# A fused embedding-interaction tower: one lookup moved a wide tile earlier, a fourth id slot, a zero fill on another engine, a new order of lookups and Gram halves

## The edit

The zero fill of the first three chunks of `w1` (128 x 1536) goes from GpSimd, where it stood ahead of the first gather, to VectorE. The id slots go from three to four. The ninth looked-up feature is looked up from the second wide tile on (before: from the third), so that it is gathered for four tiles instead of eight. In the first lookup phase with Gram halves, two more lookup halves go to the places between and after the Gram halves of the second tile, where before there was no lookup.

```diff
--- before.py
+++ after.py
@@ -18,10 +18,10 @@
 
 SETS = ((12, 22, 19, 20, 2), (8, 17, 26, 24))
 LOOKED_UP = SETS[0] + SETS[1]
-
-EXTRA_FROM = 2
 EXTRA = len(SETS[0]) - 1
-GATHERED = [f for f in range(1, F) if f not in LOOKED_UP or f == LOOKED_UP[EXTRA]]
+
+FROM = {EXTRA: 1}
+GATHERED = [f for f in range(1, F) if f not in LOOKED_UP or LOOKED_UP.index(f) in FROM]
 ROW = {f: n for n, f in enumerate(GATHERED)}
 GROUP = 4
 PARTS = 2
@@ -39,16 +39,22 @@
     return runs
 
 
-GROUPS_WITH = evenly_spaced(GATHERED, GROUP)
-GROUPS_WITHOUT = evenly_spaced([f for f in GATHERED if f != LOOKED_UP[EXTRA]], GROUP)
-NG = len(GROUPS_WITH)
-assert len(GROUPS_WITHOUT) == NG
 NL = len(LOOKED_UP)
 
 
+def looked_up_in(q):
+    return [n for n in range(NL) if q >= FROM.get(n, 0)]
+
+
 def groups_of(i):
 
-    return GROUPS_WITH if i < 2 * EXTRA_FROM else GROUPS_WITHOUT
+    looked_up = [LOOKED_UP[n] for n in looked_up_in(i // 2)]
+    return evenly_spaced([f for f in GATHERED if f not in looked_up], GROUP)
+
+
+NG = len(groups_of(0))
+LAST_FROM = max(FROM.values())
+assert all(len(groups_of(2 * q)) == NG for q in range(LAST_FROM + 1))
 
 
 def gathers_until(i, g):
@@ -56,12 +62,8 @@
     return sum(len(groups_of(j)[g]) for j in range(i + 1))
 
 
-def looked_up_in(q):
-    return [n for n in range(NL) if n != EXTRA or q >= EXTRA_FROM]
-
-
-
-TABLE_ORDER = looked_up_in(0) + ([EXTRA] if EXTRA_FROM > 0 else [])
+
+TABLE_ORDER = looked_up_in(0) + sorted(FROM, key=lambda n: (FROM[n], n))
 FIRST = [0, len(SETS[0]), NL]
 SET_OF = [0] * len(SETS[0]) + [1] * len(SETS[1])
 
@@ -80,7 +82,7 @@
 PAIR = 2 * P
 WIDE = 2 * PAIR
 SLOTS = 4
-WIDE_SLOTS = 3
+WIDE_SLOTS = 4
 BUILT = 3
 RUNS = 3
 RUN = -(-WIDE // RUNS)
@@ -124,7 +126,7 @@
     SMALL_SLOTS = F * P // (VCHUNKS * P)
     LANDINGS = SMALL_SLOTS + 3
     EMBT_UNTIL = LANDINGS - 2
-    assert SMALL_SLOTS == 3 and EMBT_UNTIL >= NL0 - len(SETS[1]) and NL0 < NL <= 3 * SMALL_SLOTS
+    assert SMALL_SLOTS == 3 and EMBT_UNTIL >= len([n for n in looked_up_in(0) if n < len(SETS[0])]) and NL0 < NL <= 3 * SMALL_SLOTS
     assert VCHUNKS % 2 == 0
     PACKED = 16 * len(TRIPLES)
 
@@ -242,7 +244,7 @@
             return 2 * NUMBER[q, n] + half
 
 
-        BY_ACT = [3, 7, 11] + [h for q in range(1, NWIDE) for h in ([2 * NUMBER[q, EXTRA]] if q >= EXTRA_FROM else []) + [2 * NUMBER[q, NL - 1]]]
+        BY_ACT = [3, 7, 11] + [h for q in range(1, NWIDE) for h in ([2 * NUMBER[q, EXTRA]] if q >= FROM[EXTRA] else []) + [2 * NUMBER[q, NL - 1]]]
 
         def builds_by_dve(h):
 
@@ -250,7 +252,7 @@
 
         def first_turns(t):
 
-            return [(p, g) for p in range(2) for g in range(NG) if (1, NL0 - 4)[p] + g // 2 == t]
+            return [(p, g) for p in range(2) for g in range(NG) if (1, EMBT_UNTIL)[p] + g // 2 == t]
 
         block = ctx.enter_context(nc.Block())
 
@@ -348,7 +350,6 @@
 
             pool.iota(row_number_i[:], pattern=[[1, VCHUNKS]], base=0, channel_multiplier=VCHUNKS).then_inc(numbers_made, 1)
 
-            pool.memset(w1[:, 0:CHUNKS, :], 0.0).then_inc(w1_zero, 1)
 
 
             def gather(i, p, slot, groups, first=False):
@@ -368,7 +369,7 @@
                 gather(0, p, p, groups_of(0), True)
             for p in range(2):
                 gather(1, p, 2 + p, groups_of(1))
-            for first, end in ((1, EXTRA_FROM), (EXTRA_FROM, NPAIR_TILES // 2)):
+            for first, end in ((1, LAST_FROM), (LAST_FROM, NPAIR_TILES // 2)):
                 if first < end:
                     with pool.Fori(first, end) as d:
                         for e in range(2):
@@ -384,7 +385,7 @@
 
             def look_up(q, n, half, first=False):
                 number = NUMBER[q, n]
-                if half == 0 and (first or (q, n) == (EXTRA_FROM, EXTRA)):
+                if half == 0 and (first or q == FROM.get(n)):
                     pe.wait_ge(low_cast, TABLE_ORDER.index(n) + 1)
                 h = built(q, n, half)
                 if h in BY_ACT:
@@ -433,11 +434,12 @@
                     for h in range(HALVES):
                         grams(i - 1, 0, h, True)
                         look_up(q, *halves[h])
-                for m in range(max(len(halves), NG)):
+                ahead = HALVES if first else 0
+                for m in range(max(len(halves) - ahead, NG)):
                     if k == 0 and m < HALVES:
                         grams(i - 1, 1, m)
-                    if m < len(halves) and not (first and m < HALVES):
-                        look_up(q, *halves[m])
+                    if m + ahead < len(halves):
+                        look_up(q, *halves[m + ahead])
                     if k != 0 and m < HALVES:
                         grams(i - 1, 1, m)
                     if m < NG:
@@ -561,6 +563,7 @@
 
             dve.wait_ge(numbers_made, 1)
             dve.tensor_copy(row_number[:], row_number_i[:]).then_inc(numbers_ready, 1)
+            dve.memset(w1[:, 0:CHUNKS, :], 0.0).then_inc(w1_zero, 1)
             dve.wait_ge(numbers_ready, 1)
             for t, n in enumerate(looked_up_in(0)):
                 build_onehot(0, n, 0, True)
@@ -637,7 +640,7 @@
                     act.copy(staged[0][:, n, :], bank[:]).then_inc(looked_staged, 1)
                 else:
                     place = act.copy(embT[:, :, LOOKED_UP[n]], bank[:, 0:PAIR])
-                    if n == NL - 1:
+                    if n == max(looked_up_in(q)):
                         place.then_inc(lookup_placed, 1)
                     act.copy(staged[1][:, n - FIRST[1], :], bank[:, PAIR:WIDE]).then_inc(looked_staged, 1)
                 if number + WIDE_SLOTS < len(LOOKUPS):
@@ -646,7 +649,7 @@
             def place_lookups(q, b, k):
                 act.wait_ge(looked_staged, NUMBER[q, max(n for n in looked_up_in(q) if SET_OF[n] == k)] + 1)
                 for n, features in PLACES[k]:
-                    if n not in looked_up_in(q):
+                    if FIRST[k] + n not in looked_up_in(q):
                         continue
                     step = features[1] - features[0] if len(features) > 1 else 1
                     at = PAIR * b if k == 0 else 0
@@ -748,7 +751,7 @@
                                 if n == EARLY:
                                     place_lookups(ahead, 1, 1)
                                 stage_lookup(q, n)
-                                if n == EXTRA - 2 and q >= EXTRA_FROM:
+                                if n == EXTRA - 2 and q >= FROM[EXTRA]:
                                     build_onehot(built(q, EXTRA, 0))
 
             for h in range(HALVES):
```

## The computation

```python
e = jnp.stack([tbl_0[ids[:, 0]], ..., tbl_25[ids[:, 25]]], axis=1)
all_emb = jnp.concatenate([r_bottom_output[:, None, :], e], axis=1)     # 2048 x 27 x 128
gram = jnp.einsum('bfd,bgd->bfg', all_emb, all_emb)
z = gram[:, _TRIU_I, _TRIU_J]                                           # 351 values each
h = jnp.concatenate([z, r_bottom_output], axis=1)
h = jnp.maximum(h @ W_top1 + b_top1, 0.0)     # 479 x 512
h = jnp.maximum(h @ W_top2 + b_top2, 0.0)     # 512 x 256
y = h @ W_top3                                # 256 x 1
```

## Baseline

| quantity | value |
|---|---|
| median of 3 runs | 382.35 us (382.03 to 386.68) |
| the profiled execution, its span | 381.69 us, 379.8 us |
| TensorE matmul busy | 326.6 us, 86% of the span |
| GpSimd busy | 271.5 us, 71% |
| VectorE, ScalarE busy | 222.1 us (58%), 187.0 us (49%) |
| indirect gathers, line 362 | 280, mean 956 ns, 85.7 us idle between them |
| lookup matmuls, line 399 | 544, mean 419 ns, 147.3 us busy |
| DMA engines busy, first 40 us | 0.96 of the time |
| DMA engines busy, 80 to 280 us | 0.36 to 0.40 |

### One profiled run, no edit

The page is one execution under the profiler, slowest core; times in us unless marked ns, Lnnn a source line. Parts: engine busy times, 40 slices in busy tenths (PEclk is TensorE's granted clock), DMA queues, the critical chain, the costliest instruction groups (busy, mean ns, idle before and its releaser), DMA issues.

```text
span 379.8 us, 12565 instructions
## 1 busy us (share of the span) xinstructions
PE 326.6 (86%) x5388; PEld 259.1 (68%) x5388; DVE 222.1 (58%) x364; ACT 187.0 (49%) x321; POOL 271.5 (71%) x291
## 2 busy tenths in 40 slices
PE   0697597788999999798999999998999989849887
PEld 0475475566787778586886778686777778538676
DVE  4798699178484929199293938488384902121240
ACT  1488673264343854356333864375344854453322
POOL 7778777777777777777777777777777777777410
PEclk9999989969999999899999999999999999977999
DMA  6999836225322542334422542254422412322200
GB/s 167 249 205 241 212 93 153 77 70 154 81 76 67 132 114 66 80 85 125 113 69 75 128 110 68 77 123 100 101 74 69 104 52 69 78 73 57 57 24 5
DMA packets 32537, 38.66 MB, mean 102 GB/s; under 512 B 9790, under 2 KB 26387, under 8 KB 32481
## 3 DMA queue, kind: packets, MB, share of 16 engines
q0 software_dynamic: 9056, 18.42, 19.4%
q10 hardware_dynamic: 14148, 10.03, 11.6%
q1 hardware_dynamic: 9277, 9.39, 9.7%
HBM read 34.71 MB, written 0.01 MB: 91 GB/s over the span
## 4 chain that ended last, share of the span: by engine, by line
PE 47%; POOL 13%; DVE 11%; issue 9%; DMA 9%; ACT 7%; SPq 2%; ACTq 1%; POOLq 0%; DVEq 0%
PE looked_ps L399 15%; POOL rows L362 13%; PE mlp_ps L457 11%; PE gram_ps L425 10%; DVE onehot L540 9%; PE mlp_ps L485 6%; PE turned L411 5%; DMA ids_wide<-ids_looked 4%; DMA gram<-tbl 3%; ACT onehot L667 3%; PE mlp_ps L495 2%; SPq L330 2%; ACT onehot L670 2%; ACT gram L262 1%; DVE embT L272 1%
## 5 line engine op out<-in xcount | busy, mean ns | idle before, releaser
L362 POOL DMA_INDIRECT rows<-tbl,ids_now x280 | 267.8, 956 | 85.7 <-issue 82.6
L399 PE MATMUL looked_ps<-onehot,parts 125*128 125x512 f32 x544 | 147.3, 419 | 25.7 <-DVE parts L559 16.2
L540 DVE TENSOR_SCALAR onehot<-ids_wide,row_number 128x513 fp32r<-128x513 int32 x240 | 161.7, 737 | 10.0 <-DMA ids_wide<-ids_looked 9.5
L399 PEld LDWEIGHTS looked_ps<-onehot,parts 125*128 125x128 f32 x544 | 103.0, 198 | 53.3 <-issue 15.1
L272 DVE COPY embT<-turned 128x256 f32<-128x256 f32 (+2 forms) x84 | 48.6, 587 | 127.8 <-PE turned L411 127.8
L262 ACT COPY gram<-gram_ps 27x432 f32<-27x432 f32 x124 | 63.3, 510 | 66.9 <-PE gram_ps L425 57.5
L425 PE MATMUL gram_ps<-embT 128*27 128x27 f32 x4096 | 60.0, 196 | 18.1 <-issue 12.5
L425 PEld LDWEIGHTS gram_ps<-embT 128*27 128x27 f32 x4096 | 48.8, 107 | 35.2 <-issue 29.5
L411 PE MATMUL turned<-identity,rows 128*128 128x128 f32 x280 | 48.4, 284 | 7.0 <-DMA rows<-tbl,ids_now 6.3
L457 PE MATMUL mlp_ps<-z,w 126*128 126x256 f32 (+1 forms) x204 | 47.1, 369 | 0.0
L411 PEld LDWEIGHTS turned<-identity,rows 128*128 128x128 f32 x280 | 34.8, 143 | 17.6 <-DMA rows<-tbl,ids_now 8.3
(11 more groups left out here) (33 smaller groups left out, 80.7 us busy)
## 6 DMA issues: line engine op xcount, KB each, us to landing
ids_wide<-ids_looked ACTq DMA_DIRECT2D x32, 256.5 KB
rows<-tbl,ids_now POOLq DMA_INDIRECT x280
gram<-tbl SPq DMA_DIRECT2D x4, 448.0 KB
bottom<-bottomT SPq DMA_DIRECT2D x8, 128.0 KB
gram<-tbl ACTq DMA_DIRECT2D x2, 448.0 KB
embT<-tbl SPq DMA_DIRECT2D x2, 448.0 KB
z<-gram SPq DMA_DIRECT2D x16, 39.0 KB
z<-gram SPq DMA_DIRECT2D x15, 34.5 KB
```

The source lines that it names most:

```text
L362: pool.indirect_dma_start(rows[p][:, ROW[f], :], None, tables[f - 1], bass.IndirectOffsetOnAxis(ap=ids_now[:, slot, f - 1:f], axis=0),).th ...
L399: mm = pe.matmul(looked_ps[number % 2][:], parts[0:VROWS, n, part, HALF_CHUNKS * half + c, :], onehot[built(q, n, half) % BUILT][0:VROWS, ...
L540: ins = dve.tensor_scalar(onehot[h % BUILT][:, c, :], ids_wide[:, number % WIDE_SLOTS, :, 0:RUN], row_number[:, k:k + 1], None, ALU.is_equal)
```

## A guess before measuring

TensorE, not the almost tied GpSimd (376.3 us alone), was taken to bound the kernel: 4.2 (lookups) - 0.4 (transposes) - 3 (hidden) - 1.5 (id slot) - 2 (rows) = -2.7 us, forecast 379.6 us, range 376.0 to 383.0 us.

## On the chip

Change in run time: +5.0%.

The changed kernel took 401.62 us (median of 6 runs, 397.48 to 402.32) against 382.15 us of the kernel before: ratio 1.0497, 95% interval 1.0442 to 1.0551, 5% slower. The profiled execution took 397.48 us with a span of 395.7 us; it is the fastest of the six, so its distances to the kernel before are some 4 us smaller than those of the medians.

The account below looks back on a forecast made before the run.

Parts of the forecast that it names:

- the two lookups put into it hide some 3 us: TensorE, 71.21 to 80.76 us (two Gram halves, two transposed groups): 9.6 us for about 5 us of work; lookups there hide 3 us.
- The strongest way to a slower time: Lookups between Gram halves only wait for one-hots, DMA queues give nothing back, 4.2 us arrive whole, partly absorbed by 2 us: 385 us.
- GpSimd loses four gathers: GpSimd's back-to-back gathers: 276 of 280 remain, at 1.26 us each, 5.0 us less.
- 1 us for the zero fill: GpSimd, ahead of the first gather: 1 us of the 1.37 us fill gained, since first ids must still land.
- the forecast 6 us: On GpSimd alone, fewer gathers and the moved zero fill would end the kernel 6 us earlier, at 376.3 us.
- not GpSimd, sets the time: After the change TensorE, ending 2.7 us earlier, sets the kernel's time instead of GpSimd.
- The added lookup, 4.2 us: TensorE gains two lookup halves of 2.12 us, 4.2 us more work.
- The 2 us of waiting for rows: TensorE, after about 287 us, waits for gathered rows, once for 2.01 us; counted as 2 us gained.
- The fourth id slot, 1.5 us: An id load starts earlier; the 12.00 us load lies on the chain, DMA engines 96% busy: 1.5 us gained.

## Afterwards

### Why the prediction was wrong

The main cause of the measured 401.62 us against 382.15 us is the new order of TensorE's work in the first lookup phase. It moved each lookup two places forward against the transposes, while VectorE kept building each one-hot behind the placement of a transposed group, and so every lookup came to depend on the transpose just ahead of it. With the old order put back and all the rest of the change kept, the kernel took 381.02 us; with the new order alone put into the kernel before it took 399.34 us. Letting VectorE build the one-hot ahead of the placement, with nothing else altered, brought the changed kernel to 387.70 us.

- **The step that failed: the sum gave the new order only a gain, "the two lookups put into it hide some 3 us", and put the waits that the order makes at nothing.** The place of the gain was right, its size uncertain. The stretch from the first of the two Gram halves to the end of the second transposed group grew from 9.90 us (71.21 to 81.11 us) to 11.01 us (70.50 to 81.51 us) with two lookups of together 4.3 us in it, so 3.2 us were hidden. Against the kernel with the old order and all the rest of the change, where the stretch took 8.22 us (71.08 to 79.30 us), only 1.5 us were. (The end of the second group in the kernel before, in the changed kernel, and in the one with the old order:)

```profile
80.21 0.90 PE L411 MATMUL turned<-identity,rows 128*128 128x128 f32 x3
```

```profile
81.02 0.49 PE L412 MATMUL turned<-identity,rows 128*128 128x128 f32 x3
```

```profile
78.40 0.90 PE L412 MATMUL turned<-identity,rows 128*128 128x128 f32 x3
```

  What the sum left out came behind that stretch. All later lookups had moved forward too, and the four rounds that followed, from one lookup to the next, took 5.75, 5.74, 7.36 and 7.39 us. TensorE waited 14.7 us ahead of six lookups (0.89 + 3.27 + 3.27 + 3.40 + 3.18 + 0.73), against 0.87 us with the old order and 2.25 us in the kernel before, and four lookups at a lower granted clock took 3.52, 3.78, 3.78 and 2.79 us instead of 2.12 us, 5.4 us more. The phase grew by 19.6 us where the forecast had about 1 us (4.2 us for the lookups less the 3 us hidden).
- **The strongest way to a slower time named the right place and the wrong size.** It said that the moved lookups would "only wait for their one-hots", and priced this, with nothing gained from the DMA queues, at 385 us: as gains that do not come. A wait that comes back in every round had not been counted. The number of one-hots built ahead (three) less the number of halves that TensorE moved forward (two) would have shown it: one is left, so each lookup hangs on the transpose just ahead of it.
- **"GpSimd loses four gathers", 5.0 us less, and 1 us for the zero fill.** The gathers fell from 280 to 276, but the first still began at 3.53 us (3.52 before): it waited for its ids, as the line below shows, so moving the 1.37 us zero fill started no gather earlier. In the changed kernel GpSimd then waited 15.6 us for transposes in all (3.0 us before) and issued its last gather at 355.9 us, later than before (355.4 us). With the old order it was at 349.1 us, 6.3 us earlier; this is close to the forecast 6 us, but not by the way that was forecast, as the 1 us for the zero fill did not come. That kernel measured only 1.4 us less than the kernel before, with an interval that includes no change.

```profile
3.53 1.15 POOL L363 DMA_INDIRECT rows<-tbl,ids_now  x1 [1.97 <-DMA ids_now<-ids]
```

- **TensorE, "not GpSimd, sets the time".** Right: its share of the chain rose from 47% to 62%, and GpSimd's fell from 13% to 8%.
- **The added lookup, 4.2 us.** Too small: with the ninth feature looked up from the second wide tile on, and nothing else changed, the kernel cost 5.9 us more (388.35 against 382.42 us).
- **The 2 us of waiting for rows, taken as time that earlier rows give back.** Mis-sized. The wait was there, but ScalarE's placement of looked-up features ran beside it in the kernel before, to 337.45 us, and TensorE's next Gram half started at 338.29 us (ScalarE's timeline, then TensorE's):

```profile
333.33 4.12 ACT L653 COPY embT<-staged 128x512 f32<-128x512 f32 x5
```

```profile
338.29 1.60 PE L425 MATMUL gram_ps<-embT 128*27 128x27 f32 x72 [0.93 <-DVE embT L548]
```

  By an estimate from these two lines, earlier rows could have won at most 0.8 us. With the old order and fewer gathers, the wait for rows is gone at this place and that for ScalarE takes its place (TensorE's timeline):

```profile
337.49 0.41 PE L412 MATMUL turned<-identity,rows 128*128 128x128 f32 x2 [0.63 <-DVE embT L274]
341.25 2.27 PE L426 MATMUL gram_ps<-embT 128*27 128x27 f32 x97 [3.35 <-ACT embT L655]
```

- **The fourth id slot, 1.5 us.** The right sign, very likely too small. The kernel with the old order has the slot, the moved zero fill and the earlier lookup and took 381.02 us; with the earlier lookup alone it was 388.35 us, so slot and zero fill together gave 7.3 us. How they share it was not run, but the zero fill started no gather earlier, while VectorE's waits for ids ahead of its one-hots fell from 9.5 to 5.5 us. The first Gram half came 2.5 us earlier in the changed kernel. The line of VectorE's one-hots on the page of the kernel before stands below; after the change its last two numbers are 5.9 and 5.5.

```profile
L540 DVE TENSOR_SCALAR onehot<-ids_wide,row_number 128x513 fp32r<-128x513 int32 x240 | 161.7, 737 | 10.0 <-DMA ids_wide<-ids_looked 9.5
```

Without its 3 us for the new order the sum gives 0.3 us more than before, and with the old order the kernel measured 1.4 us less, with an interval that includes no change. That the two are near is luck in part: the lookup cost more than its term, the slot and the zero fill gave more than theirs, and the rows could give less.

Two rules of the Trainium skill bear on the cause. Its page "TensorE: Matmul & The Clock Gate", section "Step-by-step: what each phase is for", says that matmuls stay in program order and that only weight loads are pulled ahead. The trace agrees: while a lookup waited 3.27 us for its one-hot, from 81.51 to 84.78 us, the transpose that stood behind it was not run; it started at 86.76 us. The same page of the Trainium skill, section "What's actually happening", says that the slow clock is the default and that activity releases it, with 1.2 and 2.4 GHz as its two levels. The trace agrees: the granted clock was 0.59 on average from 90 to 110 us, nearer to the lower of these levels, where TensorE idled over 3 us ahead of each lookup, and 1.00 between 120 and 160 us, where it had work throughout.

### What to carry to other kernels

When work is moved forward on one in-order engine, write down for each item what it waits for, through the other engines and back, and how many other items lie between it and the step of its own engine on which it hangs. Here two lookups lay between a transpose and the lookup that hung on it; a shift by these two turned slack into a loop in which both engines wait, and the price was paid in every round, not once. If an item must be moved, move its producer with it: build the next operand before the step that waits for the consumer. And an idle time before a wait is not slack until it is seen what else ends just after it.

### What the runs showed of the hardware

The loop cost more than its waits. A lookup of eight matmuls of 512 columns took 2.15 us at the full granted clock and up to 3.78 us after TensorE had idled 3.3 to 3.4 us ahead of each lookup for some rounds. In the changed kernel the first slow lookup of the loop (3.52 us) followed the second wait of 3.27 us; with the new order alone put into the kernel before, the first slow one (3.68 us) already followed the first such wait. The slower lookups lengthen the round and the waits in it stay as long (3.40 and 3.18 us), and the slow lookups ended only where the waits did: in the changed kernel the lookup that ScalarE's one-hot let follow without a wait took 2.79 us (109.12 us), and the next 2.12 us. That the waits keep the clock down is read from this order of events; in the kernel with the old order, without the waits, the lookups of the same stretch took 2.1 us. Waits for one-hots are not the only thing ahead of which a lookup is slow: in the kernel before, one took 3.51 us at 80.76 us, right behind a Gram half with idle times of 0.2 to 0.5 us in it.

The six executions of the changed kernel took from 397.48 us, at a mean granted clock of 0.957, to 402.32 us, at 0.940; that the clock explains this spread was not tested.
